# A token-mixing and feed-forward block on one core: two clamps and a split moved to GpSimd, the shift rewritten as one difference, row deviations on ScalarE, and a new order of work

**Trace summary.** How to read it: one execution, slowest core, us unless ns; L and a number is a source line. 1 busy time by engine, 2 the same in 40 slices (tenths; PEclk the granted TensorE clock), 3 DMA queues, 4 the chain that set the end, 5 groups by cost and what they waited for, 6 DMA issues and landing times. The chain is left out here.

```text
span 121.8 us, 1678 instructions
## 1 busy us (share of the span) xinstructions
PE 104.0 (85%) x340; PEld 55.8 (46%) x340; DVE 110.0 (90%) x224; ACT 100.4 (82%) x154; POOL 72.9 (60%) x108
## 2 busy tenths in 40 slices
PE   5957897999979797998999999997999994999260
PEld 5945451654534253544364465443463651444130
DVE  1676899999999999999999999999999999986961
ACT  2353439999997999799889999999899897699960
POOL 2049957989999959499279900999289303005000
PEclk9999999999999999999999999999999999999985
DMA  3996000000000000020003000200003003002203
GB/s 108 299 341 202 0 3 0 0 5 0 3 0 3 0 0 0 0 81 8 0 0 86 5 0 0 62 24 0 0 3 86 3 0 91 0 0 86 83 4 86
DMA packets 9450, 5.09 MB, mean 42 GB/s; under 512 B 481, under 2 KB 9185, under 8 KB 9441
## 3 DMA queue, kind: packets, MB, share of 16 engines
q1 hardware_dynamic: 8880, 4.59, 13.0%
q10 hardware_dynamic: 560, 0.40, 1.1%
HBM read 2.89 MB, written 2.10 MB: 41 GB/s over the span
## 5 line engine op out<-in xcount | busy, mean ns | idle before, releaser
L605 PE MATMUL ps_z<-hid,w_c 128*128 128x512 f32 x64 | 31.3, 599 | 2.2 <-DVE mixed_v L713 1.7
L430 ACT ACTIVATE hid<-ps_up,vec 128x512 f32<-128x512 f32 x32 | 20.9, 681 | 5.1 <-PE ps_up L572 5.0
L570 PE MATMUL ps_up<-xT_hi,w_hi 128*128 128x512 f32 x32 | 18.1, 567 | 4.7 <-DVE xT_lo L700 2.2
L605 PEld LDWEIGHTS ps_z<-hid,w_c 128*128 128x128 f32 x64 | 11.5, 189 | 14.6 <-issue 13.3
L328 POOL TENSOR_SCALAR xn<-x_sb,neg_mean,rstd 128x128 f32<-128x128 f32 x28 | 17.5, 638 | 0.2
L361 POOL TENSOR_TENSOR dv<-v_sb 128x512 f32<-128x512 f32 x8 | 10.6, 1330 | 9.3 <-ACT v_sb L472 9.3
L572 PE MATMUL ps_up<-xT_lo,w_hi 128*128 128x512 f32 x32 | 12.6, 394 | 0.0
L571 PE MATMUL ps_up<-xT_hi,w_lo 128*128 128x512 f32 x32 | 12.6, 393 | 0.0
L352 POOL TENSOR_SCALAR before_k<-xT,one_minus 128x512 f32<-128x512 f32 x8 | 8.5, 1059 | 6.8 <-ACT xT L417 6.8
L369 POOL TENSOR_SCALAR keep<-th_g 128x512 f32<-128x512 f32 x8 | 5.8, 719 | 11.3 <-ACT th_g L484 11.2
L384 ACT ACT_TABLE_LOAD x8 | 10.3, 1283 | 2.4 <-issue 2.2
(11 more groups left out here) (92 smaller groups left out, 240.1 us busy)
## 6 DMA issues: line engine op xcount, KB each, us to landing
x_sb<-x SPq DMA_DIRECT2D x7, 256.0 KB, 5.0
block_out<-res SPq DMA_DIRECT2D x7, 256.0 KB, 2.3
w_in<-squares SPq DMA_DIRECT2D x1, 256.0 KB, 3.5
w_in<-w ACTq DMA_DIRECT2D x1, 256.0 KB, 5.1
w_in<-w SPq DMA_DIRECT2D x1, 256.0 KB, 5.8
block_out<-res SPq DMA_DIRECT2D x2, 128.0 KB, 1.8
x_sb<-x ACTq DMA_DIRECT2D x1, 128.0 KB, 2.9
x_sb<-x SPq DMA_DIRECT2D x1, 128.0 KB, 2.7
```

The costliest lines, as they stand in the source:

```text
L430: act.activation(hid[b % 2][:, f, :], ps_up[f % 2][:, :], ACT.Relu, bias=vec[:, B1_COLUMN + f:B1_COLUMN + f + 1]).then_inc(done[f"hid{f}"], 1)
L570: pe.matmul(dst, hi, xT_hi[n][:, :], start=True, stop=False)
L605: ins = pe.matmul(ps_z[b % 2][:, :], w2_c[:, f, :], hid[b % 2][:, f, :], start=False, stop=last, skip_group_check=True)
```

**Old kernel.**

| | before |
|---|---|
| time, median of 2 runs | 123.67 us (123.44 to 123.9) |
| profiled execution: time / span | 123.87 us / 121.8 us |
| VectorE busy | 110.0 us (90%) |
| TensorE busy | 104.0 us (85%) |
| ScalarE busy | 100.4 us (82%) |
| GpSimd busy | 72.9 us (60%) |
| GpSimd: before_k + before_v + before_r | 8.5 + 6.2 + 5.5 us |
| GpSimd: power for the row deviations (L314) | 8.5 us |
| mean granted TensorE clock | 0.984 |

**Task.**

```python
xn = layernorm(x)                                  # per row
shifted = pad(xn, one row in front)[:, :-1]
k = (xn * mk + shifted * (1 - mk)) @ Wk            # v and r alike, with mv and mr
r = sigmoid(r_in @ Wr)
# recurrence over the 512 rows, per channel, with a running maximum mx
#   out = (e1 * num + e2 * v) / (e1 * den + e2)
#   num, den = e1s * num + e2s * v, e1s * den + e2s
s = (r * out) @ Wo
h = relu(xn @ w1 + b1)                             # 128 -> 512
z = xn + h @ w2 + b2                               # only expert 0 counts
g = silu(layernorm(z) * gamma + beta)
x = x + s * g
```

**Change tried.** VectorE no longer makes `gap_min` and `gap_max` (the two clamps in front of the exponentials) nor `xT_lo` (the low part of x): GpSimd makes all three. The mixed inputs become `shifted + mix * (x - shifted)`: GpSimd makes one difference, `step_x`, for k, v and r, in place of three products, and the first column separately (`fix`); VectorE keeps its three mixing steps, with the earlier row read from PSUM. The row deviations come from a logarithm and an exponential on ScalarE for all sequences, in groups (0, 1, 2 to 3, 4 to 7), in place of a power on GpSimd. The hidden chunks of sequence 0 are single float32 products, without the split. Statistics get buffers of their own for every sequence, each load of x its own semaphore, the PSUM banks are given out by a table, and all engines get a new order; ScalarE's list has seven loads of each table set instead of eight.

```diff
 PROGRAM = {
...
     "act": """
...
+        ln_exp ve:0 rs:0 xT:0 neg_td w1_hi wo ve:1 rs:1 hid2:0 hid1:0 hid3:0 hid0:0 xT:1 silu_set th_r:0
+        ln_exp ve:2 v_sb:0 rs:2 e_keep:0 e_new:0 hid1:1 hid2:1 hid0:1 ln_den:0 sq:0 hid3:1 xT:2 silu_set
+        th_g:0 th_a:0 ln_exp ln_var:0 xT:3 rstd2:0 ve:4 hid3:2 e_new:1 sq:1 hid0:2 e_keep:1 hid1:2 rs:4
...
     "pool": """
...
+        d:0 w1_lo nm:1 norm1:1 fix:0 w2_c xT_hi:1 d:1 fix:1 xT_lo:1 nm:2 gmax:0 gmin:0 norm1:2 norm1:3
+        d:2 dv:0 fix:2 keep:0 xT_hi:2 xT_lo:2 gmax:1 gmin:1 gmin:2 xT_hi:3 d:3 gmax:2 xT_lo:3 nm:4 dv:1
...
+BANKS = """
+z:0 up2:2 up0:3 k:3 var:2 r:2 s:2 var:3 up2:5 var:4 k:6 up0:6 s:3 v:6 r:7 s.a:7 back.a:7
...
+k:2 up0:2 var:1 up2:3 s:1 z:5 back:3
+"""
...
-                pool.tensor_tensor(rstd1[n][:, :], ve1[n][:, :], minus_half[:, :], ALU.pow).then_inc(done["rstd1"], 1)
...
+            def low_part(b):
+                n = b % 2
+                after_split(pool, "xT_hi", b)
...
+                pool.tensor_tensor(xT_lo[n][:, :], xT[n][:, 1:], xT_hi[n][:, :].bitcast(FP32),
+                                   ALU.subtract).then_inc(done["xT_lo"], 1)
+
+            def step_of_x(b):
+                n = b % 2
+                once(pool, b, "edges", EDGES)
+                after(pool, "xT", b)
+                for step in ("ink", "inv", "inr", "fix"):
                     after(pool, step, b - 2)
...
-                    pool.tensor_scalar(before[name][n][:, :], xT[n][:, 0:T], one_minus[:, which:which + 1], 0.0,
-                                       ALU.mult, ALU.add).then_inc(done["B" + name], 1)
...
+                pool.tensor_tensor(step_x[n][:, :], xT[n][:, 1:], xT[n][:, 0:T], ALU.subtract).then_inc(done["d"], 1)
+
+            def first_column(b):
...
+                pool.tensor_scalar(mixed[n][:, :, 0], vec[:, 0:3], step_x[n][:, 0:1], None,
+                                   ALU.mult).then_inc(done["fix"], 1)
+
+            def lower(b):
...
+                pool.tensor_scalar(gap_min[n][:, :], gap[n][:, :], td[:, :], None, ALU.min).then_inc(done["gmin"], 1)
+
+            def upper(b):
...
+                pool.tensor_scalar(gap_max[n][:, :], gap[n][:, :], td[:, :], None, ALU.max).then_inc(done["gmax"], 1)
...
+            def row_variance(b):
+                members = GROUPS[b]
+                rows = slice(row(members[0]), row(members[-1] + 1))
...
+                act.activation(ve1[:, rows], mv1[:, rows, 1], ACT.Ln, bias=eps[:, :]).then_inc(done["ve"], 1)
+
+            def row_inverse_std(b):
...
+                act.activation(rstd1[:, rows], ve1[:, rows], ACT.Exp, scale=-0.5).then_inc(done["rs"], 1)
...
             def up(f):
                 def step(b):
...
+                    if b == 0:
+                        pe.wait_ge(got["w1"], 16)
+                        after(pe, "xT", b)
+                        pe.matmul(dst, w1_in[:, f * P:(f + 1) * P], xT[n][:, 1:], start=True,
+                                  stop=True).then_inc(done[f"up{f}"], 1)
+                        return
...
-            def low_part(b):
-                n = b % 2
-                after(dve, "xT", b)
...
-                dve.tensor_tensor(xT_lo[n][:, :], ps_z[n][:, :], xT_hi[n][:, :].bitcast(FP32),
-                                  ALU.subtract).then_inc(done["xT_lo"], 1)
...
-                    dve.scalar_tensor_tensor(mixed[name][n][:, :], ps_z[n][:, :], vec[:, which:which + 1],
-                                             before[name][n][:, :], ALU.mult, ALU.add).then_inc(done["in" + name], 1)
+                    dve.scalar_tensor_tensor(mixed[n][:, which, 1:], step_x[n][:, 1:], vec[:, which:which + 1],
+                                             ps("z", b)[:, 0:T - 1], ALU.mult, ALU.add).then_inc(done["in" + name], 1)
...
-                dve.tensor_scalar(gap_min[n][:, :], gap[n][:, :], td[:, :], None, ALU.min).then_inc(done["gap_min"], 1)
...
-                dve.tensor_scalar(gap_max[n][:, :], gap[n][:, :], td[:, :], None, ALU.max).then_inc(done["gap_max"], 1)
```

More of the change, by code:

```diff
@@ L47 @@
+        hid2:7 silu_set th_g:6 th_a:6 hid3:7 hid0:7 th_g:7 silu:5 v_sb:7 th_a:7 th_r:6 silu:6 sq.a:7
+        sq.b:7 th_r:7 ln_exp ln_var.a:7 ln_var.b:7 rstd2.a:7 rstd2.b:7 silu_set silu.a:7 silu.b:7
     """,
     "dve": """
-        bnA:0 bnB:0 aggr1:0 one_minus norm1:0 bn:1 cols aggr1:1 w2_sum xT_lo:0 inv:0 ink:0 bn:2 inr:0 mx:0
-        bn:3 gap:0 aggr1:2 gap_min:0 gap_max:0 bn:4 aggr1:3 den:0 bn:5 xT_lo:1 inr:1 ink:1 rel:0 zn:0 inv:1
-        mx:1 aggr1:4 gap:1 dev:0 gap_max:1 ink:2 xT_lo:2 adev:0 gap_min:1 wkv:0 mx:2 gated:0 gap:2 den:1
@@ L52 @@
[L52 to L56, removed]
@@ L57 @@
-        gap_max:6 zn:5 prod:3 den:6 gated:4 res:3 rel:5 ink:7 rel:6 xT_lo:7 dev:5 prod:4 adev:5 mx:7 wkv:5
-        gap:7 res:4 gated:5 inr:7 gap_min:7 inv:7 prod:5 gap_max:7 dev:6 den:7 adev:6 wkv:6 rel:7 res:5
-        gated:6 zn:6 prod:6 dev:7 res:6 adev:7 wkv:7 zn.a:7 gated:7 zn.b:7 prod.a:7 prod.b:7 res.a:7 res.b:7
+        bnA:0 bnB:0 aggr1:0 norm1:0 bn:1 aggr1:1 ink:0 cols w2_sum inr:0 bn:2 bn:3 inv:0 mx:0 aggr1:2
+        gap:0 aggr1:3 inv:1 bn:4 bn:5 ink:1 den:0 aggr1:4 aggr1:5 bn:6 inr:1 rel:0 aggr1:6 mx:1 ink:2
@@ new lines @@
+        gap:1 bn:7 mx:2 aggr1:7 gap:2 dev:0 zn:0 adev:0 wkv:0 inv:2 gated:0 inr:2 den:1 den:2 rel:1
+        inv:3 ink:3 rel:2 inr:3 zn:1 dev:1 prod:0 adev:1 wkv:1 gated:1 mx:3 gap:3 ink:4 prod:1 res:0
+        inv:4 dev:2 den:3 adev:2 wkv:2 rel:3 zn:2 ink:5 inr:4 gated:2 mx:4 gap:4 prod:2 dev:3 mx:5 gap:5
+        adev:3 wkv:3 gated:3 zn:3 inv:5 den:4 inr:5 den:5 rel:4 ink:6 rel:5 zn:4 mx:6 gap:6 inr:6 dev:4
+        inv:6 adev:4 wkv:4 ink:7 gated:4 res:1 inv:7 mx:7 dev:5 gap:7 adev:5 wkv:5 prod:3 res:2 den:6
@@ L60 @@
+        gated:5 den:7 inr:7 rel:6 zn:5 prod:4 zn:6 rel:7 res:3 res:4 dev:6 adev:6 prod:5 wkv:6 gated:6
+        dev:7 adev:7 wkv:7 res:5 prod:6 zn.a:7 gated:7 zn.b:7 res:6 prod.a:7 prod.b:7 res.a:7 res.b:7
     """,
     "pool": """
-        w1_lo Bv:0 Bk:0 Br:0 w2_c rstd1:1 neg_mean1:1 norm1:1 rstd1:2 neg_mean1:2 xT_hi:1 Br:1 Bk:1 Bv:1
-        norm1:2 dv:0 keep:0 neg_mean1:3 Bk:2 neg_mean1:4 xT_hi:2 rstd1:3 Br:2 Bv:2 rstd1:4 norm1:3 norm1:4
-        Br:3 xT_hi:3 Bk:3 dv:1 keep:1 Bv:3 rstd1:5 neg_mean1:5 norm1:5 keep:2 dv:2 xT_hi:4 neg_mean1:6 Bk:4
@@ new lines @@
+        xT_hi:5 fix:5 keep:3 dv:3 xT_lo:5 gmax:4 gmin:4 d:6 xT_hi:6 gmin:5 gmax:5 xT_lo:6 fix:6 norm1:7
+        dv:4 keep:4 gmin:6 d:7 dv:5 gmax:6 fix:7 xT_hi:7 keep:5 xT_lo:7 gmin:7 gmax:7 dv:6 keep:6 dv:7
+        keep:7
+    """,
+}
+BANKS = """
+z:0 up2:2 up0:3 k:3 var:2 r:2 s:2 var:3 up2:5 var:4 k:6 up0:6 s:3 v:6 r:7 s.a:7 back.a:7
+b2m up0:0 r:0 up1:3 s:0 v:2 up2:4 z:6 back:4 var.b:7
+up1:0 z:1 z:4 z:7 s.b:7 back.b:7
+up2:0 v:0 v:1 up3:3 up3:4 up1:4 k:4 k:5 up0:5 r:4 k:7 var:6 up0:7 s:6 back:6
@@ L71, with named @@
+up3:0 k:0 up0:1 up3:1 var:0 up3:2 up1:2 r:1 back:0 up0:4 v:3 up3:5 up1:6 v:5 up1:7 s:4 v:7
+up1:1 k:1 z:3 v:4 back:1 var:5 back:2 up2:7 up3:7 s:5 var.a:7
+up2:1 z:2 r:3 up1:5 up3:6 up2:6 r:5 r:6 back:5
+k:2 up0:2 var:1 up2:3 s:1 z:5 back:3
+"""
+WARM_BANK = 7
+FREED_BY = {"z": ["zn"], "k": ["gap"], "v": ["v_sb", "wkv"], "r": ["gated"], "up0": ["hid0"], "up1": ["hid1"],
+            "up2": ["hid2"], "up3": ["hid3"], "var": ["ln_var"], "s": ["prod"], "back": ["res"]}
 HALVED = {"sq", "var", "ln_var", "rstd2", "zn", "silu", "s", "prod", "back", "res"}
+def named(token):
+    step, _, b = token.partition(":")
+    name, _, half = step.partition(".")
+    return name, half, int(b) if b else None
@@ L74, in tokens, with bank_tables @@
 def tokens(engine):
     for token in PROGRAM[engine].split():
[L77 to L89, removed]
+        yield named(token)
+def bank_tables():
+    bank_of, held_before = {}, {}
+    for bank, row in enumerate(BANKS.strip().split("\n")):
+        previous = None
+        for token in row.split():
+            bank_of[named(token)] = bank
+            held_before[named(token)] = previous
+            previous = named(token)
+    return bank_of, held_before
@@ L153, in build_block @@
         xT_lo = pair("xT_lo", P, T, dt=FP32R)
-        before = {n: pair(f"before_{n}", P, T) for n in "kvr"}
-        mixed = {n: pair(f"mixed_{n}", P, T) for n in "kvr"}
+        step_x = pair("step_x", P, T)
+        mixed = pair("mixed", P, 3, T)
         mx = pair("mx", P, 1 + T)
@@ L180, in build_block, with ps @@
         prod = pair("prod", P, T)
[L182 to L197, removed]
+        banks = [ctx.enter_context(nc.psum_tensor(f"bank{n}", [P, T], FP32)) for n in range(8)]
+        def ps(name, b, half=""):
+            return banks[bank_of[name, half, b]]
         def sem(name):
             return ctx.enter_context(nc.semaphore(name))
-        got = {n: sem(f"got_{n}") for n in ["x0_0", "x0_1", "x1", "x_rest", "vec", "squares", "w1", "w2"]}
+        got = {n: sem(f"got_{n}") for n in ["x0_0", "x0_1"] + [f"x{b}" for b in range(1, B)]
+               + ["vec", "squares", "w1", "w2"]}
```

(175 more changed lines are left out.)

225 lines of the change are left out of this document (79 added, 146 removed).

**Predicted.** VectorE bounds the middle (71.1 of 72 us), then ScalarE and TensorE: some 3.5 us there, 1 for ScalarE's list, about 1 for the start, perhaps half for banks, about 6 us in sum: 117.6 us, 113 to 123 in 8 of 10.

**Outcome.** The kernel now needs 0.64% more time.

The changed kernel takes 125.05 us (median of 43 runs) against 124.16 us (median of 42), and the ratio is 1.0064, 95% interval 1.0037 to 1.0090. It is a little slower, where 5% faster was forecast. The ratio leaves out each kernel's slow runs, of which the profiled execution of the changed kernel is one (126.54 us, span 124.7 us, mean granted TensorE clock 0.959, against 0.970 to 0.986 in the runs kept), so its profile is read for who waits for whom, not for the time.

The account below looks back on a forecast made before the run.

Parts of the forecast that it names:

- the price of a clamp: On GpSimd: sixteen clamps of the form of keep, 0.72 us or somewhat more each.
- stays off the limit as a sum: GpSimd over the whole span: gives up about 20 and 10 us, gains about 20 + 14, ends at some 78 us.
- VectorE was the limit: From 24 to 96 us: VectorE busy 71.1 of 72 us; the change takes 14.6 us from it.
- ScalarE's shorter list: On ScalarE: two table loads of 1.28 us fewer, about 1.5 us of short instructions more; 1 us of time gained.
- the limit pass on to TensorE and ScalarE: Between 12 and 110 us: the tighter of the two, at 94 to 95%, comes to about 98%; some 3.5 us.
- the start: First chunks wait neither for the split nor for w1's low part; about 1 us gained.
- the banks: Freer banks may give half a microsecond.
- The strongest way to a slower kernel: GpSimd's in-order list: 1 us wait per sequence from gap to den, no gain, about 128 us; slower by over 2%: 0.11.

**Why the prediction was wrong.**

**The main cause.** GpSimd's list, worked off in order, was filled by the two clamps in front of the exponentials, and that held up the other engines. The minimum and the maximum take GpSimd 1.56 us (median) on a 128x512 float32 tile, 28.1 us in all sixteen instructions, where products in the same place take 0.69 us and 13.3 us. With products in place of the clamps, and nothing else changed, the kernel took 111.4 us instead of 125.05 us (before: 124.16 us), and GpSimd's share of the chain of work that ended last fell from 41% to 4%. With the clamps alone put back on VectorE it took 120.45 us, 0.976 of the time before. The rest of the change does make the kernel faster; the clamps on GpSimd give all of it back.

**The step that failed: the price of a clamp.** The prediction took 0.72 us "or somewhat more" for each from `keep`, a multiply and an add on GpSimd, because the instruction has the same form (tensor and scalar) and size. No row of the kernel before showed a minimum or a maximum on GpSimd. The term came out 2.4 times too small: 28.1 us instead of 11.5 us for the sixteen. The price belongs to the operation: with an add of 0 behind the minimum and maximum they took still longer (2.00 and 2.10 us) and the kernel 132.5 us. VectorE gave no sign of it, for there the clamps took 0.53 and 0.62 us, less than most other steps. The Trainium skill, "GPSIMD Engine Reference", section 4.1 Engine selection, advises VectorE for element-wise add, multiply and maximum, and calls GpSimd roughly line-rate for one input. For the clamps the runs agree with that advice (120.45 us with them on VectorE, 125.05 us on GpSimd), but one rate does not hold for all one-input steps here: a maximum took 1.56 us, a product 0.69 us.

**The second step that failed: "stays off the limit as a sum".** The prediction added up GpSimd's work over the whole span, to some 78 us (its own terms give about 77), and asked no more of it; 85.1 us were measured. That is 68% of the span, which looks harmless. From 12 to 48 us it is 35.66 of 36 us, for the first sequences' normalised rows, splits, differences and clamps meet there. In this stretch VectorE fell from 35.0 us before to 29.0 us and TensorE from 31.9 to 30.5 us. A sum over the span can't show that. What the full list is worth was measured apart: in the kernel with products, one minimum per sequence that nothing reads was added to GpSimd's list. GpSimd was then as busy as in the changed kernel (85.5 us), and the time rose from 111.4 to 121.8 us, though the steps in front of the exponentials stayed short. But the share of a stretch alone doesn't tell the price either: from 12 to 48 us GpSimd was busy 34.40 us in the kernel of 111.4 us and 34.50 us in that of 121.8 us. With the first TensorE got 35.69 us of work done there, with the second 31.42 us, for part of GpSimd's time went into work that nobody needed.

**What was right.** VectorE was the limit, and it was relieved: its busy time fell from 110.0 to 98.1 us (forecast 14.6 us less, measured 11.9), and the three mixing steps stayed as long as they were (0.73 against 0.74 us each). ScalarE's shorter list came too (100.4 to 97.3 us; a little over 1 us was forecast).

**The gain itself was sized too low.** The prediction let the limit pass on to TensorE and ScalarE, with the tighter of them going from 94 to 95% busy to 98%, added 2.5 us for ScalarE's list, the start and the banks, and came to 6 us. With products for the clamps both reached 99% of 60 to 96 us, and the kernel was 12.3 us faster than the 123.74 us of the kernel before beside it. TensorE's busy time also shrank, from 104.0 to 101.4 us, and the start got denser: in the first 12 us TensorE was busy 9.7 us and in the next 12 us all of them, against 8.3 and 10.5 us before. So an engine's busy time in the kernel before was no lower bound for the kernel after.

**The way to the other side was named, with too low a chance.** The strongest way to a slower kernel was given as GpSimd's in-order list, with a wait on the path from `gap` (what the clamps read) to the scan `den`, and 128 us; slower by over 2% had a chance of 0.11, within 2% had 0.14. The list is what came, and such a wait showed too: `den` waited 7.5 us in all for the two exponentials, and these 10.5 us for the clamps. But most of the loss came back with the list filled and those steps short, so the path alone was not it. Nor was the gain gone: the rest of the change, worth 2.4% with the clamps on VectorE, held the time at 125.05 us.

**What to carry to other kernels.**

Price a step that moves to another engine by a row of the same operation on that engine, not of the same form and size; where no row has it, take the price as open and widen the range. Look at the receiving engine's share by stretch, not over the span: at 68% on average it may have almost no gap for 36 us. Then test what that is worth, for a full stretch alone doesn't tell: shorten a step there, or add one that nothing reads. In these lists that run in order, each microsecond more on GpSimd cost 0.7 to 0.95 us of the time (10.4 us for 14.3 us of unread minima, 0.92 to 0.95 us for the clamps), though VectorE had been the limit before.

**What the runs showed of the hardware.**

- On GpSimd, 128x512 float32, medians: multiply by a constant and add a column 0.69 us, minimum or maximum with a column 1.56 to 1.57 us (the unread minimum of the weights too, 1.56 us), the maximum with an added zero 2.10 us. On VectorE, in the run with the clamps back there, the same clamps took 0.48 to 0.53 us (median; 0.74 us on the mean).
- TensorE's granted clock fell after a long wait for a late step. In the trace after, windows of 2 us (columns: window, length, busy time of TensorE, its weight loads, VectorE, ScalarE and GpSimd, granted clock, DMA); from 76 to 78 us there is no matmul at all:

```profile
74.00:76.00 2.00, 1.24 (x3) 0.30 (x2) 2.00 (x4) 0.33 (x1) 2.00 (x2) 1.00 0.00 0
76.00:78.00 2.00, 0.00 (x0) 0.00 (x0) 0.46 (x1) 0.78 (x2) 2.00 (x2) 1.00 0.00 0
78.00:80.00 2.00, 1.34 (x3) 0.84 (x3) 0.26 (x1) 2.00 (x4) 0.41 (x1) 0.50 0.00 0
80.00:82.00 2.00, 2.00 (x5) 1.21 (x4) 2.00 (x3) 2.00 (x5) 0.00 (x0) 0.50 0.00 0
```

The timeline of this stretch (start, length, engine, what, idle before it) shows why: TensorE's next step waited for a hidden chunk, which stood in ScalarE's list behind the exponential that waited for the maximum:

```profile
75.00 2.19 POOL L392 TENSOR_SCALAR gap_max<-gap,td 128x512 f32<-128x512 f32 x1
...
77.22 0.72 ACT L520 ACTIVATE e_keep<-gap_max,td 128x512 f32<-128x512 f32 x1 [2.89 <-POOL gap_max L392]
77.85 1.25 ACT L471 ACTIVATE hid<-bank,vec 128x512 f32<-128x512 f32 x2
...
78.66 2.04 PE L626 MATMUL bank<-sq,averager 128*128 128x512 f32 x2 [3.39 <-ACT hid L471]
```

TensorE had stood idle for 3.39 us. Then it ran at 0.50, the lower of its two levels, 1.2 instead of 2.4 GHz, until a little before 85 us, so here a late step cost more than its wait. A matmul of the second pass over the split took 0.63 us there, 0.39 us at the full clock. In the run with products for the clamps the clock stayed at 1.00 through both middle stretches, and TensorE's longest wait for another engine was 1.5 us. What the lower clock cost of the kernel's time no run measured.
